# Second Q projection of the first token block: two fp32 products replaced by six products of rounded parts

### What is the reference?

```python
def layer0(queries, ctx, Wq, bq, Wk, bk, Wv, bv):     # queries (2, 1024, 256), ctx (2, 77, 256)
    Q = queries @ Wq + bq                              # the change is in here
    K = ctx @ Wk + bk
    V = ctx @ Wv + bv
    scores = einsum('hbqd,hbkd->hbqk', heads(Q), heads(K)) / sqrt(16)
    attn = softmax(scores)
    return merge(einsum('hbqk,hbkd->hbqd', attn, heads(V))) + queries
# layer 1: layernorm, self attention over the 1024 tokens, cross attention to ctx,
#          and a feed-forward block of width 1024 with gelu, each added to its input
...
```

### What does the change do?

The second half of the first block, `("q0", 0, 1)`, is now computed from parts as well. A new tile of 8 KB per partition, `x_first_parts`, lies over the first layer's unused `prob1`. ScalarE writes the first block's tokens rounded to fp32r, one 128x512 tile for each of the two chunks (`x0high`), and VectorE subtracts them from the fp32 tokens, again two tiles (`x0low`). In the plan both stand ahead of the first projection `("q0", 0, 0)`, which still reads fp32 operands, and behind the first K projection. TensorE runs six matmuls of 512 columns on parts where it ran two fp32 products. The weights' parts were already made for the second block.

```diff
-    plan = [("warm", "start", 8), ("k0", 0), ("warm", "q0", 8), ("q0", 0, 0), ("rk0", 0), ("k0", 1)]
+    plan = [("warm", "start", 8), ("k0", 0), ("warm", "q0", 8)] + [("x0high", c) for c in range(KC)] + [("x0low", c) for c in range(KC)] + [("q0", 0, 0), ("rk0", 0), ("k0", 1)]
     plan += [("rq0", 0), ("rq0", 1), ("q0", 0, 1), ("rq0", 2), ("rq0", 3)] + [("qsplit", c) for c in range(KC)]
...
+        x0_parts = nc.alloc_sbuf_tensor_at("x_first_parts", [P, PARTS, KC, BLK], F32R, offset=prob1_at)
+        x0_s = [x0_parts[:, n] for n in range(PARTS)]
...
+        x0_high, x0_low = sem("x0_high"), [sem(f"x0_low{c}") for c in range(KC)]
...
                 if kind == "q0":
                     pe.wait_ge(*((in_second, 16) if i == 0 else (in_third, 16)))
-                    if w[1]:
+                    if w[1] or i:
+                        x, high, low = (x_s, x_high, x_low) if w[1] else (x0_s, x0_high, x0_low)
                         pe.wait_ge(wq_split, i + 1)
                         for k, a, b in [(k, a, 0) for k in range(KC) for a in range(PARTS)] + [(k, 0, 1) for k in range(KC)]:
-                            pe.wait_ge(*((x_low[k], 1) if b else (x_high, k + 1)))
-                            ins = mm(ps, wq_s[:, i, a, k, :], x_s[b][:, k, :], start=(k, a, b) == (0, 0, 0), stop=(k, a, b) == (KC - 1, 0, 1))
+                            pe.wait_ge(*((low[k], 1) if b else (high, k + 1)))
+                            ins = mm(ps, wq_s[:, i, a, k, :], x[b][:, k, :], start=(k, a, b) == (0, 0, 0), stop=(k, a, b) == (KC - 1, 0, 1))
                         return ins
...
+                elif kind == "x0high":
+                    act.wait_ge(in_xT[0], 16)
+                    act_fn(x0_s[0][:, i, :], xT[:, i, 0:BLK], ACT.Copy).then_inc(x0_high, 1)
...
+                elif w[0] == "x0low":
+                    c = w[1]
+                    dve.wait_ge(x0_high, c + 1)
+                    vec.tensor_tensor(x0_s[1][:, c, :], xT[:, c, 0:BLK], x0_s[0][:, c, :].bitcast(FP32), ALU.subtract).then_inc(x0_low[c], 1)
```

### Where does the old version spend its time?

The page is one execution under the profiler, slowest core; times in us unless marked ns, Lnnn a source line. Parts: engine busy times, 40 slices in busy tenths (PEclk is TensorE's granted clock), DMA queues, the critical chain, the costliest instruction groups (busy, mean ns, idle before and its releaser), DMA issues.

```text
span 171.0 us, 3633 instructions; the slowest of 8 cores (169.7 to 171.1 us)
## 1 busy us (share of the span) xinstructions
PE 161.6 (94%) x1209; PEld 103.4 (60%) x1212; DVE 115.5 (68%) x241; ACT 106.7 (62%) x207; POOL 54.4 (32%) x92
## 2 busy tenths in 40 slices
PE   7899989989999899999989999999999999999993
PEld 2466658646435587667644454455446757788993
DVE  5935679674785799988688998940152777555940
ACT  3055445866889667564778888888992439554610
POOL 7831303872541213330000013069380670014000
PEclk9999999999999999999999999999999999999999
DMA  5671433497000001448370694800000000000001
GB/s 133 156 196 32 171 73 124 99 184 240 24 4 11 9 0 17 167 97 206 96 160 4 139 237 185 243 6 2 0 4 0 0 0 4 0 2 4 0 4 61
DMA packets 8737, 13.23 MB, mean 77 GB/s; under 512 B 560, under 2 KB 5104, under 8 KB 8720
## 3 DMA queue, kind: packets, MB, share of 16 engines
q1 hardware_dynamic: 8720, 13.00, 29.3%
HBM read 10.15 MB, written 2.62 MB: 75 GB/s over the span
## 4 chain that ended last, share of the span: by engine, by line
PE 75%; DVE 7%; DMA 6%; ACT 6%; issue 3%; SPq 0%; POOL 0%; ACTq 0%; DVEq 0%; POOLq 0%
PE PS L940 14%; PE PS L903 8%; PE PS L814 7%; PE PS L861 6%; PE PS L698 4%; PE PS L891 4%; DMA xT<-in_xT 4%; PE PS L795 3%; PE PS L770 3%; PE PS L802 3%; PE PS L722 3%; PE PS L872 3%; PE PS L845 3%; DMA QK<-mrow 3%; PE PS L832 2%
## 5 line engine op out<-in xcount | busy, mean ns | idle before, releaser
L1185 DVE TENSOR_REDUCE na_half<-PS 128x2 f32<-128x1024 f32 x32 | 38.6, 1223 | 4.5 <-PE PS L861 4.0
L1105 ACT ACTIVATE prob<-PS 128x512 f32<-128x512 f32 x64 | 34.4, 597 | 5.2 <-PE PS L903 4.9
L940 PE MATMUL PS<-prob,Vst 128*32 128x256 f32 (+2 forms) x384 | 31.1, 407 | 0.2 <-ACT prob L1105 0.2
L1103 ACT ACTIVATE prob<-PS 77x512 f32<-77x512 f32 x32 | 17.6, 589 | 4.9 <-PE PS L891 4.2
L814 PE MATMUL PS<-parts,selects 128*128 128x512 f32 (+2 forms) x72 | 17.3, 366 | 1.0 <-DVE parts L1133 0.7
L1005 ACT ACTIVATE parts<-PS,first 128x512 fp32r<-128x512 f32 (+2 forms) x12 | 7.1, 591 | 17.4 <-PE PS L698 9.2
L1366 POOL CAST mp<-na 128x16 fp32r<-128x16 f32 (+1 forms) x12 | 2.7, 226 | 47.3 <-issue 25.0
L903 PEld LDWEIGHTS PS<-Qh,QK 64*128 64x128 f32 x128 | 9.9, 185 | 11.1 <-ACT prob L1105 8.3
L903 PE MATMUL PS<-Qh,QK 64*128 64x256 f32 x128 | 16.0, 326 | 0.5 <-issue 0.5
L861 PE MATMUL PS<-QK,Qh 64*128 64x512 f32 x64 | 14.4, 441 | 0.4 <-DVE na_half L1185 0.2
L940 PEld LDWEIGHTS PS<-prob,Vst 128*32 128x32 f32 (+1 forms) x384 | 8.0, 108 | 9.9 <-issue 5.5
(11 more groups left out here) (137 smaller groups left out, 301.6 us busy)
## 6 DMA issues: line engine op xcount, KB each, us to landing
k_rows<-parts SPq DMA_DIRECT2D x6, 256.0 KB
QK<-k_rows SPq DMA_DIRECT2D x4, 384.0 KB, 5.8
late<-in_late SPq DMA_DIRECT2D x5, 256.0 KB, 5.0
xT<-in_xT SPq DMA_DIRECT2D x2, 512.0 KB, 5.5
X<-in_x SPq DMA_DIRECT2D x2, 512.0 KB, 5.8
xT<-in_w SPq DMA_DIRECT2D x2, 512.0 KB, 7.9
w<-in_w SPq DMA_DIRECT2D x1, 1024.0 KB, 7.1
w_sa<-in_saw SPq DMA_DIRECT2D x1, 768.0 KB, 5.5
```

The costliest lines, as they stand in the source:

```text
L940: ins = mm(out, weight, moving, start=(kt == 0), stop=(k != 1 or kt == KT - 1))
L1103: ins = act_fn(prob0[0:CTX, u % 2, n, :], ps[0:CTX, :], ACT.Exp, scale=SCALE)
L1105: ins = act_fn(prob1[:, u % PROBS1, n:QUAD:2, :], ps.rearrange("p (h t) -> p h t", h=2), ACT.Exp, scale=SCALE)
L1185: return vec.tensor_reduce(na_half[:, g % 2, tb, :, n, tile], ps.rearrange("p (s k) -> p s k", s=2), AX.X, ALU.max, negate=True)
```

### What were the times without the change?

| | before |
|---|---|
| median of 3 executions | 172.97 us (172.85 to 173.05) |
| profiled execution, its time | 172.95 us |
| its span on the slowest core | 171.1 us (the eight cores: 169.7 to 171.1) |
| granted TensorE clock, all cores | 0.999 to 1.000 |
| busy share of the span | TensorE 94%, VectorE 68%, ScalarE 62%, GpSimd 32% |
| chain that ended last | TensorE 75%, VectorE 7%, DMA 6%, ScalarE 6% |

### Faster or slower?

The edit hardly moved the run time (+0.39%).

| | before | changed |
|---|---|---|
| median of 22 executions each | 173.01 us | 173.64 us |
| ratio, 95% interval | 1 | 1.0039 (1.0025 to 1.0052) |
| profiled execution, its time | 172.95 us | 173.26 us |
| its span on the slowest core | 171.1 us | 171.4 us |
| mean span of its eight cores | 170.3 us | 170.4 us |

The change makes the kernel slower by 0.63 us. Forecast was 172.85 us and no change that matters.

A forecast was written before the change was run, and what follows sets the result against it. Bound where changed by a thread hopping between TensorE, ScalarE and VectorE; a 0.26 us projection gain against 0 to 0.4 us subtraction delay gave -0.26 to +0.14 us, taken as about -0.1 us: 172.85 us, range 172.5 to 173.35 us.

The forecast's parts named there:

- Six passes save 0.26 us: First block's changed projection on TensorE: two fp32 products, 1.88 us, give way to six passes on parts, 1.62 us.
- The gain runs through to the end: Chain behind the changed projection: TensorE does most of it, so the 0.26 us gain was carried to the kernel's end.
- The two subtractions fit into a hole of 1.42 us, or cost 0.4 us for all: VectorE before the first projection's low part: 1.36 us of work just fits, or low part and later TensorE start 0.4 us late.
- The strongest way to the other side: VectorE's subtractions wait for GpSimd's until 10.24 us; low part starts at 11.6 us, net loss 0.41 us, 173.4 us; slower: chance 0.20.
- the middle of -0.26 and +0.14 us: Whole kernel: midpoint between full projection gain and net loss from a late low part, put at about -0.1 us.

### Why was the prediction wrong?

**The main cause of the loss was not in the prediction at all.** The change adds two instructions to VectorE, and that moves a fetch of 8 KB of VectorE's instructions from 1.1 us after the end of the program to just ahead of the packets of the output's last store. That store's wait is the last thing the program does. It went from 1.75 us to between 2.08 and 2.36 us on all eight cores of the profiled execution. With two one-column memsets on VectorE and nothing of the change, the kernel before became slower by 0.27% (0.17 to 0.38%), with the same longer wait. With eight of them it kept its time (ratio 1.0001) and its wait of 1.75 us on most cores, since the fetch then came at 156 us. And the change with eight more memsets had a ratio of 0.9987, where the change as it stands had 1.0039 and, measured once more, 1.0024. In the mean span over all cores the fetch costs about 0.55 us, more than the 0.36 us that the shorter projection saves.

**"Six passes save 0.26 us" was right in kind, a little small.** The projection went from 1.88 to 1.55 us, 0.33 us saved. The 1.62 us that the prediction took for the new one belonged to a projection in the second block.

**"The gain runs through to the end" is the step that failed.** It assumed that whatever lies behind the change runs as before, and gave the end of the program no term. In the profiled executions the changed kernel issued its last store 0.29 us earlier than the kernel before, mean of the eight cores, and then waited 0.41 us longer for it, since the fetch of instructions had moved there. That the gain itself does run through is shown with both costs taken away: the subtractions behind the low part and eight more memsets gave a mean span 0.36 us under that of before, about the 0.33 us that the projection saves. The lead in one pair of profiled executions does not show it, as the kernel before with eight memsets led by 0.37 us there and was no faster (ratio 1.0001).

**"The two subtractions fit into a hole of 1.42 us, or cost 0.4 us for all" had the mechanism and not the spread.** The prediction reckoned 0.68 us each when alone, 1.36 us for both, or 1.84 us beside GpSimd, as two such subtractions take in the kernel before at 56 us. They took 1.78 to 1.85 us with GpSimd's subtractions beside them, 1.49 to 1.58 us on cores where the two engines met less, and 1.28 us when they were moved behind the low part. So VectorE and GpSimd do hold each other up when both subtract tiles in SBUF. The Trainium skill, page "SBUF — State Buffer", section "SBUF: two separate sides", says that a VectorE operation with two SBUF inputs and a GpSimd operation that reads SBUF exclude each other for a whole instruction; the rows agree: on the slowest core both engines took longer side by side (VectorE 1.82 us for the pair, GpSimd 1.11 us, was 0.73 us). But the hole of VectorE, 1.42 us, was read from one core of one execution. Its length depends on when the tokens land (the first projection started between 7.16 and 8.63 us) and when VectorE has finished the selection matrices (7.6 to 9.3 us). From the start of the first projection to the first restacking it took 3.54 to 3.62 us on every core before. With the change it took 3.54 to 3.74 us on six cores of the profiled execution and 4.17 and 4.57 us on two, mean 3.82 us: next to nothing on most cores and 0.6 to 1.0 us on some, 0.23 us in the mean. Since the metric is the slowest of eight cores, such a spread can cost more than its mean; that was not measured apart. With the subtractions behind the low part the ratio was 1.0009 (1.0000 to 1.0019) where the change as it stands had 1.0039 (1.0025 to 1.0052) and, when it was measured once more, 1.0024 (1.0008 to 1.0041). The last interval overlaps with the first, so this cost is less sure than that of the fetch.

**The strongest way to the other side was the wrong one.** "Slower, at 173.4 us, because the subtractions wait for GpSimd" gave a time near the measured 173.64 us, but from a delay that should strike every core and that struck two in eight; with it taken out the kernel was still not faster than before. The range ended at 173.35 us, under even that 173.4 us, and held no term for the end of the program. A sum was off as well, without weight here: the middle of -0.26 and +0.14 us is -0.06 us, which is 172.91 us and not 172.85 us.

**The account.** With the subtractions behind the low part and the fetch moved away by eight memsets, only the shorter projection is left, and the kernel is 0.36% faster than before (0.22 to 0.49%, from four executions). The same with the fetch back on the store has 1.0009, the same with the subtractions back ahead has 0.9987 (0.9974 to 0.9999), and with both costs, the change as it stands, it is 1.0039 and 1.0024. In mean spans over all cores, against the kernel before on the same chip: -0.36 us for the shorter projection, +0.55 us for the fetch (0.57 us in the kernel before with two memsets), about +0.2 us for the delay in front; together 0.39 us, where the change as it stands had +0.26 us when it was measured once more, so these terms are good to some 0.15 us. The wait of the store itself grew by 0.37 us in the profiled execution with the two memsets; where the other 0.2 us of its mean span come from was not settled.

**One part stays open.** In 15 of 232 core executions of the change the mean granted clock was 0.98 to 0.99 of full speed, in none of 376 of the kernel before. In the first 21 executions of the change nine had such a core; it took 1.5 us longer than the others (172.2 against 170.7 us), and without those nine the median is 173.36 us, not 173.53 us, so up to 0.2 us of the loss there may go with it. Where the change was measured once more (eight executions, three with such a core), leaving them out changes the median by 0.01 us. It was never seen (208 core executions on three kernels) with the subtractions behind the low part or with the two memsets alone. With the subtractions ahead and eight memsets it was seen only once in 96, though there too TensorE stood idle for 0.9 us before the first restacking on one core of the profiled execution, as on some cores of the change (0.87 to 0.90 us; on most it is 0.36 us). So whether it comes from that idle time is a guess that this last kernel speaks against rather than for. No profiled execution caught such a core.

### What carries over to other kernels?

When a kernel ends in a store that nothing hides, look at the DMA traffic around its end, instruction fetches too, before and after every edit, however far away the edit is; here, before the change, the fetch stood 1.1 us behind the end. A change of a few tenths of a microsecond can be judged only with this position held fixed: try the same kernel with a few idle instructions more on the engine that was edited. And a hole of an idle engine is to be read on all cores, not on one, if both of its ends hang on a DMA landing.

### What did the runs show of the hardware?

- A fetch of 8 KB of instructions that started 0.57 to 0.63 us after the issue of a 128 KB store of 144 packets, whose own first packet started at 0.79 to 0.84 us, lengthened the wait for that store from 1.75 us to 2.07 to 2.28 us. On the three cores, of 32 with the fetch there, where it started at 0.84 to 0.91 us the wait was 2.34 to 2.38 us. The packet of the fetch took 0.3 to 0.56 us, the store's packets were spread over 0.74 to 1.09 us instead of 0.52 to 0.61 us, and the longest of them took 0.13 to 0.16 us instead of 0.06 us. The Trainium skill, page "Runtime: NRT & Kernel Launch", section "Instruction fetch mechanics", calls the cost of crossing a block of instructions mostly hidden, which fits the two earlier fetches that moved with VectorE's number of instructions, from 71 to 62 us and from 28 to 26 us in the kernel before with eight memsets, at no cost (ratio 1.0001), and does not fit the one at the end. It puts a block at 16 KiB; the packets that moved with VectorE's instructions were 8 KB each.
- Where a fetch stands depended on the engine's number of instructions, and not on where they were added or what they were: two memsets at 3 us and the two subtractions at 8 to 11 us both moved it from about 172 us to about 169 us, eight memsets moved it to about 156 us.
- TensorE's six passes on rounded parts took 1.55 us for 512 columns by 256 inputs, the four passes of the fp32 product 1.88 us.
